# GpSimd scales before it stabilizes, and ScalarE copies the masks out of PSUM

### Which function is being tuned?

```python
# layer 1: x = x + rms_normed(h) * scale, after a layernorm of x
m_next = max(f_t + m, i_t)
i_s, f_s = exp(i_t - m_next), exp(f_t + m - m_next)
c = f_s * c + i_s * tz_t
n = f_s * n + i_s
h = o_t * (c / (n + 1e-6))              # a scan over the 256 tokens
# layer 2: x = x + mixture of attentions, after a layernorm of x
probs = softmax(relu(layernorm(h @ rW1.T + rb1) * ln_g + ln_b) @ rW2.T + rb2)
tp, ti = top_k(probs, 2); tp = tp / tp.sum(-1)
gates = moveaxis((one_hot(ti, 8) * tp[..., None]).sum(-2), -1, 0)
for each of 8 experts:                  # 16 heads of 8 features
    p = softmax(q @ k.T / sqrt(8))
    acc = acc + ((p @ v) @ oW.T + ob) * g[..., None]
```

### What was edited?

GpSimd scales the exponentials of the pair before in cycle 4 ahead of the stabilizer, the copy to `g_cur` and the denominators of the recurrence; VectorE makes the factors for it ahead of the gates in that cycle. ScalarE instead of VectorE copies the masks out of `ps_m`, as its last step of cycle 5. All four chunks of reciprocals of the denominators stand in cycle 6, where two stood in cycle 5.

```diff
--- before.py
+++ after.py
@@ -312,22 +312,23 @@
                     tokens_in(q2)
                 if q2 is not None and p == 3:
                     rsqrt(rs3, mv3, ve3, "mv3_ready", "ve3_ready", "rs3_ready", q2)
+                if q1 is not None and p == 4:
+                    input_times_z(q1)
+                if q1 is not None and p == 7:
+                    hidden(q1)
+                if exists(n - 1):
+                    scaled(n - 1, (p - 1) % PAIRS, 0)
+                    scaled(n - 1, (p - 1) % PAIRS, 1)
                 if p == 4:
 
                     out_done = None if isinstance(b, int) and b == 0 else b
                     if q1 is not None:
-                        input_times_z(q1)
                         stabilized(q1, out_done)
                     else:
                         pool.wait_ge(s["out_ps"], out_done)
                     pool.tensor_copy(g_cur[:, :], g_T[:, :]).then_inc(s["gcur_ready"], 1)
                     if q1 is not None:
                         denominators(q1)
-                if q1 is not None and p == 7:
-                    hidden(q1)
-                if exists(n - 1):
-                    scaled(n - 1, (p - 1) % PAIRS, 0)
-                    scaled(n - 1, (p - 1) % PAIRS, 1)
 
             rsqrt(rs1, mv1, ve1, "mv1_ready", "ve1_ready", "rs1_ready", 0)
             rsqrt(rs1, mv1, ve1, "mv1_ready", "ve1_ready", "rs1_ready", 1)
@@ -443,6 +444,10 @@
                 act.activation(prob[u][:, c * T:(c + 1) * T], ps_s[r][:, c * T:(c + 1) * T], ACT.Exp,
                                bias=negmax[:, u * 4 + c:u * 4 + c + 1],
                                accum_out=den[:, u * 4 + c:u * 4 + c + 1]).then_inc(s["probs_ready"], 1)
+
+            def masks(q):
+                act.wait_ge(s["mask_ps"], q + 1)
+                act.activation(seq(mask, q, 2 * T), ps_m[:, :], ACT.Copy).then_inc(s["mask_ready"], 1)
 
             def to_sbuf(n, p, r, src=ps_tt):
 
@@ -487,6 +492,8 @@
                     forget_input(q1)
                 if q1 is not None and p == 2:
                     output_z(q1)
+                if q2 is not None and p == 5:
+                    masks(q2)
                 if q0 is not None and p == 6:
                     forget_input(q0)
 
@@ -752,8 +759,6 @@
 
                 if p == 5 and exists(n - PAIRS):
                     finished(b - 1)
-                if q2 is not None and p == 6:
-                    masks(q2)
                 maxes(n, p, 0)
                 maxes(n, p, 1, (0,))
 
@@ -789,6 +794,9 @@
                     choose(q2)
                 if q1 is not None and p == 4:
                     forget_chunk(q1, 3)
+                if p == 4 and exists(n - 1):
+
+                    factors(n - 1, (p - 1) % PAIRS, b)
                 if q2 is not None and p == 4:
                     gates(q2)
                 if p == 4 and exists(n - 4):
@@ -800,16 +808,14 @@
                     normed_in(q0)
                 if q1 is not None and p == 6:
                     scan_c(q1)
-                if exists(n - 1):
+                if exists(n - 1) and p != 4:
                     factors(n - 1, (p - 1) % PAIRS, b if p >= 1 else b - 1)
                 if q0 is not None and p == 2:
                     moments_in(q0)
-                if q1 is not None and p == 5:
-                    denominator_chunk(q1, 0)
-                    denominator_chunk(q1, 1)
                 if q1 is not None and p == 6:
-                    denominator_chunk(q1, 2)
-                    denominator_chunk(q1, 3)
+
+                    for k in range(4):
+                        denominator_chunk(q1, k)
                 if q0 is not None and p == 7:
                     forget_add(q0)
                     forget_chunk(q0, 0)
```

### Where does the old version spend its time?

How to read it: one execution, slowest core, us unless ns; L and a number is a source line. 1 busy time by engine, 2 the same in 40 slices (tenths; PEclk the granted TensorE clock), 3 DMA queues, 4 the chain that set the end, 5 groups by cost and what they waited for, 6 DMA issues and landing times.

```text
span 1011.9 us, 33741 instructions
## 1 busy us (share of the span) xinstructions
PE 953.1 (94%) x12314; PEld 714.5 (71%) x12314; DVE 845.5 (84%) x2157; ACT 825.6 (82%) x2646; POOL 745.4 (74%) x917
## 2 busy tenths in 40 slices
PE   7788999999999999999999999999999999999998
PEld 6556676767767676676767767676676767767776
DVE  6788888888888888888888888888888888886764
ACT  3387979789797978979789797978979789797975
POOL 3158778778778768778778778778777787876765
PEclk9799999999999999999999999999999999999999
DMA  6000000000000000000000000000000000000000
GB/s 206 2 2 2 2 7 1 5 0 0 5 0 5 0 0 5 0 5 0 5 0 0 5 0 5 0 0 5 0 5 0 5 1 2 7 2 7 2 8 6
DMA packets 9503, 7.94 MB, mean 8 GB/s; under 512 B 1896, under 2 KB 8176, under 8 KB 9456
## 3 DMA queue, kind: packets, MB, share of 16 engines
q1 hardware_dynamic: 9024, 7.04, 2.2%
q10 hardware_dynamic: 432, 0.26, 0.1%
HBM read 5.20 MB, written 2.10 MB: 7 GB/s over the span
## 4 chain that ended last, share of the span: by engine, by line
PE 57%; ACT 13%; DVE 12%; POOL 12%; issue 5%; DMA 0%; DVEq 0%; ACTq 0%; POOLq 0%
PE ps_mv L909 18%; PE ps_s L1032 15%; PE ps_mv L1062 14%; PE ps_t L1048 9%; ACT prob L443 8%; POOL prob L289 7%; DVE negmax L723 3%; ACT probT L451 3%; DVE q_m L705 1%; POOL eps_m L260 1%; DVE run_m L576 1%; POOL run_n L266 1%; POOL go_n L271 1%; DVE s_f L566 1%; POOL o_sum L294 1%
## 5 line engine op out<-in xcount | busy, mean ns | idle before, releaser
L289 POOL TENSOR_TENSOR prob<-prob,fac 128x512 f32<-128x512 f32 x512 | 516.7, 1041 | 143.9 <-DVE fac L736 142.5
L443 ACT ACTIVATE prob<-ps_s,negmax 128x256 f32<-128x256 f32 x1024 | 478.0, 487 | 83.6 <-DVE negmax L723 83.4
L723 DVE TENSOR_REDUCE negmax<-ps_s 128x2 f32<-128x512 f32 x512 | 330.0, 682 | 53.3 <-PE ps_s L1032 50.4
L451 ACT ACTIVATE probT<-ps_t 128x1024 f32<-128x1024 f32 x253 | 263.5, 1042 | 58.9 <-PE ps_t L1048 57.6
L1032 PE MATMUL ps_s<-k_m,q_m 64*128 64x256 f32 x2048 | 278.6, 397 | 24.8 <-POOL prob L289 14.8
L1062 PE MATMUL ps_mv<-probT,v_m 128*64 128x256 f32 x2016 | 242.7, 380 | 2.8 <-ACT probT L451 2.7
L1032 PEld LDWEIGHTS ps_s<-k_m,q_m 64*128 64x128 f32 x2048 | 178.4, 188 | 81.8 <-issue 27.0
L443 ACT ACTIVATION_READ_ACCUMULATOR prob<-ps_s,negmax 128x1 f32 x1024 | 225.6, 220 | 0.0
L1062 PEld LDWEIGHTS ps_mv<-probT,v_m 128*64 128x64 f32 x2016 | 145.5, 136 | 77.6 <-ACT probT L451 7.6
L1048 PEld LDWEIGHTS ps_t<-ident,prob 64*128 64x128 f32 x4048 | 154.8, 139 | 47.5 <-issue 42.1
L1048 PE MATMUL ps_t<-ident,prob 64*128 64x64 f32 x4048 | 176.9, 225 | 0.7 <-ACT probT L451 0.7
(11 more groups left out here) (139 smaller groups left out, 868.3 us busy)
## 6 DMA issues: line engine op xcount, KB each, us to landing
out<-xs SPq DMA_DIRECT2D x16, 128.0 KB, 1.8
xs<-in_x SPq DMA_DIRECT2D x1, 640.0 KB, 10.9
q_w<-in_qW SPq DMA_DIRECT2D x1, 512.0 KB, 4.9
k_w<-in_kW SPq DMA_DIRECT2D x1, 512.0 KB, 5.8
v_w<-in_vW SPq DMA_DIRECT2D x1, 512.0 KB, 6.6
v_b<-in_vb SPq DMA_DIRECT2D x1, 512.0 KB, 7.4
o_w<-in_oW SPq DMA_DIRECT2D x1, 512.0 KB, 8.1
w_gates<-in_W ACTq DMA_DIRECT2D x1, 256.0 KB, 3.3
```

The source lines that it names most:

```text
L289: pool.tensor_tensor(pr, pr, bc(fac[:, u * 4 + 2 * h:u * 4 + 2 * h + 2], T), ALU.mult).then_inc(s["scaled_ready"], 1)
L443: act.activation(prob[u][:, c * T:(c + 1) * T], ps_s[r][:, c * T:(c + 1) * T], ACT.Exp, bias=negmax[:, u * 4 + c:u * 4 + c + 1], accum_out ...
L451: act.activation(dst, src[:, :].rearrange("p (o i q) -> p o i q", o=2, q=64), ACT.Copy).then_inc(s["pT_ready"], 1)
L723: dve.tensor_reduce(negmax[:, u * 4 + 2 * h:u * 4 + 2 * h + 2], ps_s[r][:, h * 512:(h + 1) * 512].rearrange("p (c k) -> p c k", c=2), AX.X ...
```

### How fast was the old version?

| what | before |
|---|---|
| median of 3 runs | 1013.44 us (1013.22 to 1014.22) |
| the profiled execution | 1014.03 us, its span 1011.9 us |
| TensorE matmul busy | 953.1 us (94%) |
| VectorE busy | 845.5 us (84%) |
| ScalarE busy | 825.6 us (82%) |
| GpSimd busy | 745.4 us (74%) |
| one sequence, from L746 at 439.72 to L746 at 500.21 | 60.49 us |
| L592, the two chunks of reciprocals in cycle 5 | 0.95 us |
| L566, the last chunk in cycle 4, in the stretch of the rows below | 496.25 to 496.79 us |
| L736, the last write of `fac` in cycle 4 | 499.99, 0.30 us |
| GpSimd idle before L260 in cycle 4 | 3.06 us, for `run_m` of VectorE |
| VectorE idle before the maxima of cycle 7 | 0.85 us, for the scores |

### Did it help?

The edit cost 2.7% of the run time.

The changed kernel takes 1039.81 us (median of 4 runs, 1039.58 to 1041.5) against 1013.33 us before in the same runs: 1.0267 times the time, 95% interval 1.0249 to 1.0284. It is slower by 26.5 us, well outside the range that was forecast.

What follows compares the result with a forecast made beforehand. The prediction took TensorE, busy for 94% of the span, as the bound. A gain of 0.3 us less about 0.1 us for reciprocals left 0.2 us in each of 13 sequences, 2.6 us in all: 1010.8 us, range 1005.5 to 1015.0.

Steps and rivals of the forecast that it cites:

- TensorE's wait of 1.24 us in cycle 6: Before the last quarter of the scores: 12 waits, 14.8 us in all, read as waiting for VectorE's mask copy.
- GpSimd's new order costs 0.6 us in cycle 5: Scaling first makes g_cur end near 503.35 instead of 501.41; ScalarE's g_T and all of cycle 5 move 0.6 us later.
- The mask copy on ScalarE costs about 0.5 us: Cycle 6: it precedes the copy out of the transposed half, which would run from about 507.9 to 509.0.
- the net is 0.3 us gained: Cycle 6: transposed half in SBUF at about 509.6, so TensorE goes on 0.3 us earlier, not 1.2 us.
- Four chunks of reciprocals in cycle 6 cost 0.1 us in a sequence: They use up the 0.85 us VectorE idled before cycle 7 and cost about 0.1 us.
- The strongest way to the other side: g_cur a further 0.5 us later, or ScalarE handing delays on: 0.3 us lost per sequence, 1017 us; slower had chance 0.20.

### Why was the prediction wrong?

The forecast was 1010.8 us (1005.5 to 1015.0), a little faster than the 1013.3 us before; the changed kernel took 1039.8 us.

The main cause: with GpSimd scaling ahead of its other steps of cycle 4, its four instructions of 1.0 us run at the same time as VectorE's chain of small gate instructions, and each of four of these that read two tensors in SBUF is held until the running GpSimd instruction ends. The chain takes 4.22 us where it took 1.36 us, the masked product, the scans and the residual sum behind it on VectorE come later, and TensorE waits 1.93 us in each of 12 sequences and 1.13 us in one, 24.3 us in all. Ahead of them, in the first sequence, it waits 3.92 us, where it waited 0.57 us. With GpSimd's order alone put back, and all else as changed, the kernel took 1004.3 us in place of 1039.8; with that order and the early factors alone put into the kernel before it took 1031.8 us in place of 1012.7.

The Trainium skill states this rule in "SBUF — State Buffer", under "Who interferes with whom": a VectorE instruction with two SBUF inputs contends with a GpSimd instruction that reads SBUF, and the one that comes second is blocked until the first has ended. The trace agrees: `g_e` and `goh`, 0.18 us each alone, took 0.96 to 0.98 us beside GpSimd instructions of 1.0 us and 0.54 us beside instructions of half the size. A reciprocal beside the scaling took 0.17 us and a mask product with one input out of PSUM 0.69 us, as without it.

The trace of the kernel before already shows the effect in cycle 6:

```profile
506.85 0.73 POOL L294 TENSOR_TENSOR o_sum<-o_m 128x256 f32<-128x256 f32 x1
...
507.12 0.48 DVE L736 TENSOR_TENSOR fac<-fac,gate 128x8 f32<-128x8 f32 x1
```

This last write of the factors has two inputs in SBUF. Over the whole trace its median is 0.167 us and its longest 0.791 us; here it ends at 507.60, with GpSimd's sum (507.58). In each of the 14 cases in which it takes over 0.4 us, it ends within 0.03 us of the end of a GpSimd instruction.

Point by point:

- *TensorE's wait of 1.24 us in cycle 6 is one for VectorE's mask copy, though the profile names GpSimd.* Right as far as it went: in the first sequence, at 86.45 us, the profile itself names the mask copy before this quarter (1.25 us). With VectorE freed there of the copy and of two chunks of reciprocals, the factors of cycle 4 early and GpSimd's order as before, the wait shrank to 0.45 us, a sequence from 60.48 to 59.71 us and the kernel by 8.4 us. But why VectorE came so late was not asked. Two normalizations in cycle 5 took 1.46 us beside the scaling, and 0.60 us when GpSimd was idle. With GpSimd's order changed and the factors early, but the masks still on VectorE, this wait went away by itself.
- *GpSimd's new order costs 0.6 us in cycle 5, through the late copy to `g_cur`, and nothing else.* This is the step that failed: in place of 0.6 us for a late copy, the new order stretched VectorE's chain from 1.36 to 4.22 us and made TensorE wait 1.93 us, and it alone, all else as changed, is worth 35.5 us. The prediction priced what waits behind GpSimd in its own queue and took VectorE's lengths as they stood, though they had been measured while GpSimd was idle for 3.06 us. The idle time looked free; VectorE was using it. The copy to `g_cur` did end late, 7.4 us after the scaling began where 6.15 us were forecast, since GpSimd also waited 1.31 us for VectorE's late scan. But it cost nothing: TensorE came 1.93 us late anyway, and the copy was over before ScalarE needed it. It showed only with half-sized instructions, as a wait of 0.29 us.
- *The mask copy on ScalarE costs about 0.5 us ahead of the copy of the transposed half, and the net is 0.3 us gained.* The size was right (the copy of the transposed half starts 0.48 us later, and TensorE waits 0.45 us), the sign depends on the rest. With GpSimd's old order the wait of 0.45 us stands in place of one of 1.24 us for VectorE; what the mask copy gives there without the moved chunks was not measured. With the new order there is no such wait left, and the copy on ScalarE costs 7.1 us: with the copy back on VectorE the changed kernel took 1032.7 us.
- *Four chunks of reciprocals in cycle 6 cost 0.1 us in a sequence.* Not shown: with two and two the changed kernel took 1039.9 us, the same.
- *The clock was left out.* In five sequences TensorE's granted clock fell from 1.00 (2.4 GHz) to 0.50 (1.2 GHz) after the wait of 1.93 us, for 3.4 us each time. With seven extra matmuls in the wait all sequences were 61.7 to 62.0 us and these five 1.0 to 1.2 us shorter, 5.6 us in all. In the first sequence it was 0.50 for 10.2 us more; what that cost was not measured apart.
- *The strongest way to the other side, 1017 us, by a later `g_cur` or a busy ScalarE.* The side was right, but neither the mechanism nor the size.

So of the 26.5 us lost, 19.1 us come with GpSimd's order and the early factors alone (1031.8 against 1012.7), and the rest, about 7 to 8 us, with the mask copy on ScalarE on top of it; the clock's 5.6 us lie inside these, and so do the 4.6 us by which the first residual sum comes later. Not shown apart is what the early factors do by themselves, and why the clock falls after some waits of 1.93 us and not after others of the same length.

### What carries over to other kernels?

Before work is moved on GpSimd, look at what VectorE does in that stretch: the lengths of its instructions that read two SBUF tensors hold only as long as GpSimd rests. A chain of short dependent instructions suffers much, since each can be held for almost a whole GpSimd instruction, and the profile counts this as VectorE's busy time. Equal instructions of very different length are its sign (0.167 us in the median and 0.791 us at the longest, before the change). And two remedies for one wait do not add up: here GpSimd's order with the early factors took the wait away, the mask copy with the moved chunks took most of it (1.24 to 0.45 us), and together they left little but their costs.

### What did the runs show of the hardware?

- A VectorE instruction of 0.17 us took 0.96 us beside GpSimd instructions of 128x512 (1.0 us each) and 0.54 us beside those of 128x256. Splitting the GpSimd work nearly halved a single delay, but the work grew from 4.03 to 5.38 us. A part of this is the split itself: the pieces that met no scan started 0.57 us apart, so eight would take about 4.6 us (an estimate). The rest came with the two pieces beside VectorE's scans, 0.99 us each in place of 0.61.
- The normalization from SBUF to SBUF, a `tensor_scalar` of 128x128 with only one tensor input, is affected as well: two of them took 1.46 us beside GpSimd's scaling and 0.60 us without it; the second ended at 506.97, the GpSimd instruction at 506.89. The Trainium skill, in the same section of "SBUF — State Buffer", says that `tensor_scalar` can take a mode that uses the shared port. The two times agree with it; that these two were in that mode no trace shows.
- A wait of 1.93 us on TensorE was followed by half the granted clock for 3.4 us (515.9 to 519.3 us in one sequence) in five of twelve sequences of the changed kernel, in three of twelve with GpSimd's order and the early factors alone, and in four of twelve with the mask copy back on VectorE.
